# Row maxima sent to the second attention pass by small matmuls and a copy; expert units one in four steps; head transposes behind them

## The edit

The two blocks become one, and the early part is rearranged: the query tokens are taken from the key tokens (a reversed copy of one half) instead of being loaded and normalised apart; the root is taken on GpSimd by a power instead of on ScalarE; the bias's squares and exponentials alternate on ScalarE; 2 DMAs of the start are issued by ScalarE; the expert weights have 4 buffers instead of 8 and their last two loads come inside the steps; there are 4 bias buffers instead of 5. Tokens come and go in a layout that needs no rearranging. In the steps:

- The maxima of each head are turned by four matmuls of 128 columns, one for each 128 queries, straight onto partitions 96 and 97, and one ScalarE copy of 2 x 512 writes them to `qs`. There is no `mT` and no DMA. The contraction has 98 rows instead of 128.
- The second pass runs 6 steps behind the first, the exponential 8, the weighing 10.
- Expert units 0 and 1 have their first layers ahead of the steps; the others come one in four steps from step 3, the last gate at step 55. The splits of `w1` for experts 3 to 7 lie in steps 5, 13, 21, 29 and 37.
- All head transposes come behind the last unit, two a step from step 62 on.
- In the steps behind the last unit GpSimd adds the bias of 4 of 8 tiles instead of 5.
- `vu` has 9 columns a head instead of 32.

```diff
-        T_LAG, E_LAG, PV_LAG, MAX_AT = 8, 10, 12, 5
+    T_LAG, E_LAG, PV_LAG, MAX_AT = 6, 8, 10, 5
-        FILL = [0, 1, 2, 3, 4, 6, 7]
-        FIRST = [(-1, 0, 0, 0, 0, 1, 3)] + [(k, 0, 0, 0, 0, 1, 3) for k in FILL]
-        LATER = [(T_LAG + 2 + QT * i, 1, 1, 1, 2, 3, 6) for i in range(UNITS - len(FIRST))]
+    FIRST = [(-1, -1, -1, -1, -1, 4, 7), (-1, -1, -1, -1, -1, 5, 8)]
+    LATER = [(3 + 4 * i, 1, 1, 1, 2, 3, 5) for i in range(UNITS - len(FIRST))]
-        SPLIT_AT = [None, None, 0, 0, 0, 0, 4, 5]
+    HIGH_AT = [None, None, 0, 4, 12, 20, 28, 36]
+    SPLIT_AT = [None, None, 1, 5, 13, 21, 29, 37]
-        TURN_AT = [max(DOWN_AT[-1] + 1 + h, h * QT + OUT_AT + 2) for h in range(H)]
+    TURN_AT = [max(DOWN_AT[-1] + 2 + h // 2, h * QT + OUT_AT + 2) for h in range(H)]
-            return PATTERN[k % QT][n]
+        return (PATTERN if k + T_LAG < DOWN_AT[-1] else PATTERN_END)[k % QT][n]
```

```diff
 def turn_max(h, k):
     pe.wait_ge(s_mp, SPLIT * (h + 1))
...
-    nc.tensor.matmul(ps[rows, B_MAX, 0:P], m2[:, :, :].rearrange("p n t -> p (n t)"), ident_b[:, :],
-                     start=True, stop=True, tile_position=at).then_inc(s_mt, 1)
+    for t in range(QT):
+        mm = nc.tensor.matmul(ps[MROW:BROWS, B_MAX, t * P:(t + 1) * P], m2[:, :, t], ident_b[:, :],
+                              start=True, stop=True, tile_position=(0, MROW))
+    mm.then_inc(s_mt, 1)
 def copy_max(h):
     act.wait_ge(s_mt, h + 1)
-    if h >= 2:
-        act.wait_ge(s_mr[(h - 2) % ROWS], 16 * ((h - 2) // ROWS + 1))
-    if h < H - 1:
-        nc.scalar.copy(mT[:, h % 2, :], ps[0:MPART * QT, B_MAX, 0:P]).then_inc(s_mc, 1)
-    else:
-        nc.scalar.copy(last_mT[LM, :], ps[LM, B_MAX, 0:P]).then_inc(s_mc, 1)
+    if h >= ROWS:
+        act.wait_ge(s_t, 2 * QT * (h - ROWS + 1))
+    nc.scalar.copy(qs[MROW:BROWS, h % ROWS, :], ps[MROW:BROWS, B_MAX, :]).then_inc(s_mc, 1)
-def load_max(h):
-    sp.wait_ge(s_mc, h + 1)
-    if h >= ROWS:
-        sp.wait_ge(s_t, 2 * QT * (h - ROWS + 1))
-    sp.dma_start(qs[KM:P, h % ROWS, :].rearrange("n (t q) -> n t q", q=P),
-                 mT[:, h % 2, :]).then_inc(s_mr[h % ROWS], 16)
 def key_scores(k):
     h, t = divmod(k, QT)
-    if t == 0 and h < H - 1:
-        pe.wait_ge(s_mr[h % ROWS], 16 * (h // ROWS + 1))
-    elif t == 0:
-        pe.wait_ge(s_lone, 1)
-        pe.wait_ge(s_lm, 1)
-    rows = P if h < H - 1 else LM.stop
+    if t == 0:
+        pe.wait_ge(s_mc, h + 1)
 def join_max(h):
-    nc.vector.tensor_tensor(negmax[:, h % 2, :], negmax2[:, h % 2, 0, :], negmax2[:, h % 2, 1, :],
-                            ALU.min).then_inc(s_mn, 1)
+    nc.vector.tensor_reduce(negmax[:, h % 2, :], negmax2[:, h % 2, :, :], AX.X,
+                            ALU.min).then_inc(s_mn, 1)
```

The loads of the steps, in the order in which SyncE now issues them:

```diff
+load_bias(0)
+sp.wait_ge(s_p3, G)
+sp.dma_start(k_parts.rearrange("h d n t -> (h d) n t"), parts_k[:, :, :]).then_inc(s_pst, 16)
+for m in range(NPART):
+    store_q(m)
+load_bias(1)
+sp.wait_ge(s_pst, 16 * (NPART + 1))
+load_rows(1)
+sp.wait_ge(s_cc, 1)
+sp.dma_start(comb_dram, comb_rows[:, :]).then_inc(s_cst, 16)
+load_bias(2)
+load_rows(2)
+sp.wait_ge(s_cst, 16)
+load_comb(0)
+load_rows(3)
+load_bias(3)
+load_rows(4)
+load_comb(1)
+load_w1(2)
+for k in range(LAST):
+    if 1 <= k <= 2:
+        load_comb(k + 1)
...
```

More of the change, by code:

```diff
@@ L54, in fused_layer @@
     comb_dram = nc.dram_tensor("comb_rows", (E * QT, P), F32).ap()
+    STEPS = H * QT
+    T_LAG, E_LAG, PV_LAG, MAX_AT = 6, 8, 10, 5
+    OUT_AT = PV_LAG + QT - 1
+    Z_BUF, PT_BUF, ST_BUF = 4, 6, 3
+    V, G_ = "vector", "gpsimd"
+    PATTERN = [(G_, G_), (V, G_), (V, G_), (V, G_)]
+    PATTERN_END = [(V, G_), (V, G_), (V, G_), (V, G_)]
+    FIRST = [(-1, -1, -1, -1, -1, 4, 7), (-1, -1, -1, -1, -1, 5, 8)]
+    LATER = [(3 + 4 * i, 1, 1, 1, 2, 3, 5) for i in range(UNITS - len(FIRST))]
+    GATE_AT, UP_AT, TANH_AT, SILU_AT, TIMES_AT, WEIGHT_AT, DOWN_AT = zip(
+        *FIRST, *((k, *(k + lag for lag in lags)) for k, *lags in LATER))
@@ new lines, in fused_layer, with key_bank, before, is_step @@
+    adders = [adder(i) for i in range(2 * STEPS)]
+    moved = [adders[:i + 1].count(G_) for i in range(2 * STEPS)]
+    by_vector = [adders[:i + 1].count(V) for i in range(2 * STEPS)]
+    FOUR = STEPS - T_LAG + 1
+    def key_bank(k):
+        return 0 if k >= FOUR and (k - FOUR) % 2 == 0 else 2
+    def before(k):
+        return k - 1 if k < FOUR else k - 2
+    def is_step(k):
+        return 0 <= k < STEPS
+    def tiles_of(k, who):
+        return [i for i in (2 * k, 2 * k + 1) if adders[i] == who] if is_step(k) else []
@@ new lines, in head_at, with drain_weighs, units, gates @@
+    def head_at(k, at):
+        h, r = divmod(k - at, QT)
+        return h if r == 0 and 0 <= h < H else None
+    def drain_weighs(k):
+        first = last = k - PV_LAG
+        if k >= WEIGH_SOONER:
+            last += 1
+        if k > WEIGH_SOONER:
+            first += 1
+        return [i for i in range(first, last + 1) if is_step(i)] if k >= STEPS else []
+    def units(at, k):
+        return [u for u in range(UNITS) if at[u] == k]
+    def gates(k):
+        return sum(at < k for at in GATE_AT)
@@ L56, in fused_layer, with turns, out_bank, rows_count @@
+    def turns(k):
+        return sum(h * QT + MAX_AT <= k for h in range(H))
+    def out_bank(h):
+        return B_OUT if h < H - 1 else B_UP
+    def rows_count(h):
+        first = 2 * NPART if h % ROWS == 0 else 0
+        return 32 * (h // ROWS) + (16 * first if first else 32)
     with ExitStack() as ctx:
@@ new lines, in fused_layer @@
+        ffnT = sb("ffnT", [P, Q])
+        attn = sb("attn", [P, QT, D])
+        attnT = sb("attnT", [P, Q])
+        rsum = sb("rsum", [P, H, QT])
+        result = y[:, 0, :].rearrange("p (t c) -> p t c", t=QT)
+        stats = sb("stats", [P, KT, 6])
+        mv = sb("mv", [P, KT, 2])
+        veps = sb("veps", [P, KT])
+        rstd = sb("rstd", [P, KT])
+        mhalf = sb("mhalf", [P, KT])
+        warm = sb("warm", [P, 1])
+        r_sb = sb("r_sb", [P, E])
+        prio = sb("prio", [P, E])
@@ L89, in fused_layer @@
+        small = sb("small", [P, 7, QT, E])
+        sm1 = sb("sm1", [P, 6, QT])
         comb = sb("comb", [P, E, QT])
         comb_rows = sb("comb_rows_sb", [E * QT, P])
[L91 to L102, removed]
@@ L127, in fused_layer @@
[L127 to L131, removed]
+        comb_all = sb("comb_all", [P, E, Q])
+        x_keys = comb_all[:, 0:2, :].rearrange("p e t -> p (e t)").rearrange("p (t d) -> p t d", d=D)
+        xn = comb_all[:, 2:4, :].rearrange("p e t -> p (e t)").rearrange("p (t d) -> p t d", d=D)
+        resid = comb_all[:, 4:7, :]
+        wi = comb_all[:, 7, 0:3 * D]
@@ L133, in fused_layer @@
+        pT = sb("pT", [P, PT_BUF, 2, 512])
+        spare = pT[0:HC, :, :, :].rearrange("p b n c -> p (b n c)")
+        bump = [spare[:, c * REL:(c + 1) * REL] for c in range(NC)]
+        rel = spare[:, NC * REL:(NC + 1) * REL]
+        z = sb("z", [P, Z_BUF, 2, 512])
+        xT, xTq = z[:, 0, :, :], z[:, 1, 0, :]
         s_x = [sem(f"x_loaded{g}") for g in range(G)]
@@ new lines, in fused_layer @@
+        s_mp = sem("max_split_step")
+        s_mt = sem("max_transposed")
+        s_mc = sem("max_copied")
+        s_t = sem("key_scores_done")
+        s_da = sem("bias_added_by_vector")
+        s_mvd = sem("scores_moved")
+        s_ga = sem("bias_added_by_gpsimd")
+        s_e = sem("exp_done")
+        s_pv = sem("pv_done")
+        s_ev = sem("out_kept")
+        s_fT = sem("ffn_copied")
+        s_onef = sem("ones_row_ready")
+        s_ot = sem("out_transposed")
+        s_ft = sem("ffn_transposed")
@@ new lines, in fused_layer, with part @@
+        s_rs = sem("residual_summed")
+        s_rc = sem("sums_inverted")
+        s_an = sem("attn_normalised")
+        s_at = sem("attn_transposed")
+        s_atc = [sem(f"attnT_copied{n}") for n in range(2)]
+        s_gt = sem("gate_projected")
+        s_si = sem("sigmoid_done")
+        s_ml = sem("gated_done")
+        s_fi = sem("result_done")
+        s_out = sem("result_stored")
+        def part(j, n):
+            return parts_q[:, n, :] if j == 0 else parts_k[:, n, (j - 1) * 512:j * 512]
@@ L259, in weight @@
[L259 to L273, removed]
@@ new lines, in _ @@
+                for k in range(LAST):
+                    if 1 <= k <= 2:
+                        load_comb(k + 1)
+                    if k == 3:
+                        sp.dma_start(x_own[:, :, :], x_q).then_inc(s_own, 16)
+                        load_comb(4)
+                    if k == 7:
+                        load_w1(3)
+                        for e in range(5, E):
+                            load_comb(e)
+                        sp.dma_start(wg[:, :], w_gate).then_inc(s_late, 16)
+                        for n in range(2):
+                            sp.dma_start(bg[:, :, n, :],
+                                         b_gate.rearrange("(a p d) -> a p d", a=1, p=2)).then_inc(s_late, 16)
```

(185 more changed lines are left out.)

814 lines of the change are left out of this document (279 added, 535 removed).

## The computation

```python
xn = layernorm(x)                                   # x: (4, 1024, 128)
# attention: H = 16, HD = 8
k, v, q = split(xn @ w_in)
scores = einsum('bhqd,bhkd->bhqk', q, k) / sqrt(HD) + tisa_bias    # tisa_bias: sum of 21 bumps of (key - query), per head
attn = einsum('bhqk,bhkd->bhqd', softmax(scores), v)
a, g = split(attn @ w_gate + b_gate)
attn_out = a * sigmoid(g)
# experts: 8, hidden 256, top 2
topk_w, sel = top_k(softmax(xn @ router_w.T), 2)
h = einsum('td,eid->tei', xn, w1)
y = h[..., 256:] * silu(h[..., :256])
ffn = einsum('tei,ehi,te->th', y, w2, combine)
return x + attn_out + ffn
```

## Where the time went without the edit

| | us |
|---|---|
| median of 3 runs | 206.7 |
| lowest, highest run | 205.37, 219.15 |
| span of the profiled execution, slowest core | 203.5 |
| spans of the 8 cores in it | 200.2 to 203.5 |
| PE busy | 172.6 (85%) |
| VectorE busy | 168.6 (83%) |
| GpSimd busy | 140.7 (69%) |
| ScalarE busy | 135.7 (67%) |

### One profiled run, no edit

How to read it: one execution, slowest core, us unless ns; L and a number is a source line. 1 busy time by engine, 2 the same in 40 slices (tenths; PEclk the granted TensorE clock), 3 DMA queues, 4 the chain that set the end, 5 groups by cost and what they waited for, 6 DMA issues and landing times.

```text
span 203.5 us, 4615 instructions; the slowest of 8 cores (200.2 to 203.5 us)
## 1 busy us (share of the span) xinstructions
PE 172.6 (85%) x1573; PEld 87.9 (43%) x1573; DVE 168.6 (83%) x451; ACT 135.7 (67%) x213; POOL 140.7 (69%) x148
## 2 busy tenths in 40 slices
PE   4389958794943979999999999999999879779993
PEld 4353844461520434454444544444444324324562
DVE  5788886864860799999999999999899999999913
ACT  5794542410111486898888988889899797798921
POOL 8903957225840978899999999999898878882000
PEclk9958995899995799999999999999999999999999
DMA  4996249589996033415153251541523500000001
GB/s 113 183 328 236 56 100 282 70 189 245 242 208 208 14 95 95 133 55 180 30 166 120 69 180 31 166 138 58 183 87 108 175 9 4 0 4 0 3 0 53
DMA packets 10493, 23.48 MB, mean 115 GB/s; under 512 B 1496, under 2 KB 5372, under 8 KB 10342
## 3 DMA queue, kind: packets, MB, share of 16 engines
q1 hardware_dynamic: 10470, 23.19, 40.7%
HBM read 21.26 MB, written 1.65 MB: 113 GB/s over the span
## 4 chain that ended last, share of the span: by engine, by line
PE 47%; DMA 14%; DVE 12%; POOL 4%; issue 3%; SPq 2%; ACT 2%; POOLq 0%; DVEq 0%; ACTq 0%
PE ps L890 12%; PE ps L875 12%; PE ps L853 9%; DVE biased_s L1000 6%; DMA qs<-mT 6%; DMA comb_all<-comb_rows 5%; PE ps L272 4%; POOL z L820 3%; DMA k_parts<-parts_k 3%; DVE negmax L1008 2%; DVE z L1018 2%; PE ps L222 2%; PE ps L223 2%; PE ps L221 2%; PE ps L903 1%
## 5 line engine op out<-in xcount | busy, mean ns | idle before, releaser
L820 POOL TENSOR_TENSOR z<-st,bias 128x512 f32<-128x512 f32 x70 | 88.8, 1281 | 16.7 <-ACT st L1089 16.3
L1000 DVE CUSTOM_DVE_ANT_0 biased_s<-ps,bias 128x512 f32<-128x512 f32 x128 | 82.7, 685 | 17.9 <-PE ps L853 15.2
L1096 ACT ACTIVATE pT<-z 128x1024 f32<-128x1024 f32 x64 | 67.3, 1060 | 0.4 <-DVE z L1018 0.2
L1089 ACT COPY st<-ps 128x512 f32<-128x512 f32 x70 | 39.4, 584 | 25.1 <-PE ps L875 24.6
L853 PE MATMUL ps<-ks,qs 126*128 126x512 bf16 x128 | 42.5, 393 | 6.2 <-DVE negmax L1000 5.6
L875 PE MATMUL ps<-qs,ks 128*128 128x512 bf16 (+1 forms) x128 | 39.6, 391 | 6.9 <-DMA qs<-mT 6.2
L890 PE MATMUL ps<-pT,vu 128*32 128x128 f32 x1024 | 41.0, 278 | 0.0
L1018 DVE TENSOR_TENSOR z<-ps,bias 128x512 f32<-128x512 f32 x58 | 38.7, 686 | 1.2 <-PE ps L875 1.2
L890 PEld LDWEIGHTS ps<-pT,vu 128*32 128x32 f32 x1024 | 24.2, 109 | 16.5 <-issue 13.7
L264 POOL TENSOR_TENSOR y<-yu,comb_all 128x512 f32<-128x512 f32 x16 | 20.4, 1278 | 13.6 <-DMA comb_all<-comb_rows 13.0
L853 PEld LDWEIGHTS ps<-ks,qs 126*128 126x128 bf16 x128 | 11.5, 100 | 35.8 <-DVE negmax L1000 23.1
(11 more groups left out here) (121 smaller groups left out, 164.5 us busy)
## 6 DMA issues: line engine op xcount, KB each, us to landing
bias<-bias_rel SPq DMA_DIRECT2D x16, 704.0 KB, 5.5
ks<-k_parts SPq DMA_DIRECT2D x15, 144.0 KB
bias<-w1T SPq DMA_DIRECT2D x4, 512.0 KB, 10.0
comb_all<-comb_rows SPq DMA_DIRECT2D x8, 256.0 KB, 11.3
qs<-q_parts SPq DMA_DIRECT2D x15, 72.0 KB
w2s<-w2T SPq DMA_DIRECT2D x1, 1024.0 KB, 9.6
k_parts<-parts_k SPq DMA_DIRECT2D x1, 768.0 KB, 6.0
x_keys<-x_k SPq DMA_DIRECT2D x2, 256.0 KB, 5.4
```

The costliest lines, as they stand in the source:

```text
L820: nc.gpsimd.tensor_tensor(z[:, k % Z_BUF, n, :], st[:, at % ST_BUF, :], bias[:, (k // QT) % BIAS_BUF, off:off + Q], ALU.add).then_inc(s_ga, 1)
L1000: nc.vector.tensor_tensor_reduce(biased_s[:, n, :], ps[:, n, :], bias[:, h % BIAS_BUF, off:off + 512], -1.0, HIGHEST, ALU.add, ALU.min, ne ...
L1089: nc.scalar.copy(st[:, at % ST_BUF, :], ps[:, key_bank(i // 2) + i % 2, :]).then_inc(s_mvd, 1)
L1096: nc.scalar.activation(pT[:, k % PT_BUF, :, :], z[:, k % Z_BUF, :, :], ACT.Exp).then_inc(s_e, 1)
```

## Measured

Run time went up by 6.4%.

The changed kernel takes 218.45 us (median of 4 runs, 216.77 to 219.62) against 206.03 us for the kernel before beside it: a ratio of 1.0644, 95% interval 1.0558 to 1.073. It is slower by 12.4 us where 17 us less were forecast.

A forecast was written before the change was run, and what follows sets the result against it. PE was taken to set the pace: step 6 at 42 us, 58 steps of 2.16 us (125 us) to 167 us, a 20 us tail to a 187 us span, plus 2 us: 189 us, range 184 to 196.

The forecast's parts named there:

- The step that failed: Steps from step 6: PE sets the pace, 8.49 us per four steps or 2.12 a step, taken as 2.16.
- The GpSimd term: Heads with a split, every other up to the tenth: adds, weighting and split make GpSimd tight at 9.05 us.
- The start: Early steps: second pass could start near 39 us; step 6 taken at 42 us, a middle case.
- way to a slower kernel: Whole kernel: GpSimd paces PE at 9.6 us a head, early loads stall until 50 us; 211 us, slower, chance 0.02.
- the combine weights: Start: their broadcast loads may hold up the second pass; one ended at 50.91 us, PE needs the first at step 7.
- The transfer of the maxima: Before head 0's second pass: the 2 KB transfer, 12.95 us in the chain of waits, goes.
- The extra small matmuls: Each head on PE: three more small matmuls to turn the maxima add perhaps 0.2 us a head.
- What follows the first pass: Tail: 21 us before, loses two steps of lag and gains the late head transposes, giving 20 us.

## Review

### Why the prediction was wrong

The forecast was 189 us, faster, with PE setting a pace of 2.16 us a step; the time was 218.45 us, slower than the 206.03 of the kernel before.

**Main cause: the order of lags and units, not the work.** The change moved two things against each other: the second pass came to 6 steps behind the first instead of 8, and the expert units' gates came to step 3 of a head's steps 0 to 3, with the down projection 5 steps behind, instead of step 2 and 6 behind. With both put back and all the rest of the change kept, the kernel took 207.02 us, 11.4 us less, and the ratio to the kernel before fell from 1.0644 to 1.0092. A head (four steps) with an expert unit in it then took 8.59 us, as against 9.40 in the changed kernel, 10.35 where GpSimd also has a split of `w1` in it, and 8.49 in the kernel before. Either one put back alone gave nothing: 218.14 us with the lags, 218.87 us with the units.

**The step that failed was to take 8.49 us a head as PE's sum, and to carry that sum over.** It was PE's sum, busy 8.49 of 8.49 us, only because in the old order PE waited for no other engine. The prediction said that PE sets the pace and added 0.04 us a step for small matmuls and GpSimd; the trace shows 2.48 us a step from step 9 to the end of the first pass (59.1 to 195.6 us, 55 steps), 0.32 over the 2.16, which makes 18 us. The first three of these steps took 9.0 us with the granted clock at 0.52, 2.5 us over; the other 15 fell in the 52 steps from 68.1 us on, nearly all at a clock of 1.00. The first-pass scores have two PSUM banks, so a step takes about what the busier of PE and VectorE needs in that step. By intervals of the trace (first pass 0.43 us, second 0.54, weighing 0.57, layer 0.69, down projection 0.86, turned maxima 0.25; VectorE 0.61 a maximum and 0.60 another operation) the four steps of a head need 3.1, 2.45, 1.54 and 2.23 us, 9.3 in sum, where 9.40 was measured in the heads without a split, and in heads of either kind with lags of 8 or with the splits shortened. The waits of VectorE and PE, seen in turn in the head read (0.47 us for VectorE; 0.25 and 0.22 us for PE), fit this reading, and so does the kernel with the units alone put back, whose up and down projections lie in different steps: its heads without a split took 8.72 to 9.14 us. The sum by the busier engine is an estimate and comes out high: it gives 9.6 us with lags of 8, where 9.40 was measured, and 8.95 us for the order before, where 8.49 was measured; a step borrowing from its neighbour would explain that and was not tested.

**The GpSimd term was right in kind and mis-sized.** The prediction counted 9.05 us of GpSimd work in a head with a split (without the two 0.2 us instructions that split the maxima) and let it raise the pace by next to nothing. Measured was 10.35 us a head, as the split stands in the queue ahead of the weighting that the down projection waits for. Four of the splits shortened to 32 columns gave 213.5 us, 5 us less. The split was counted as work where it had to be counted as delay. With lags of 8 alone put back the same splits cost nothing at 9.40 us a head, and with lags and units put back two heads with one split took 17.53 us (122.40 to 139.93), 0.35 us more than two without.

**The start came 10.6 us later than assumed.** The prediction put step 6 at 42 us, so step 9 at 48.5; they came at 47.3 and 59.1. Three things lie in this, and no run tells what each was worth. PE waited 4.33 us for the key rows of head 1 (before 43.66 us); the prediction had that only in its way to a slower kernel. It waited 2.37 us for the combine weights, which the prediction named: the broadcast for unit 2 landed at 56.72 us, as the store before it alone took 5.55 us, with the DMA engines 93% busy from 30 to 40 us. And the prediction left out PE's clock, though the kernel before had granted clocks of 0.66 from 30 to 40 us and 0.83 from 60 to 80. The changed kernel in its start (columns as in the table of busy times above):

```profile
30.00:40.00 10.00, 5.21 (x10) 1.64 (x10) 8.32 (x27) 1.40 (x4) 1.65 (x3) 0.60 0.93 247
40.00:50.00 10.00, 6.34 (x17) 2.30 (x18) 5.28 (x15) 2.13 (x4) 1.54 (x2) 0.50 0.68 209
50.00:60.00 10.00, 7.63 (x23) 3.75 (x22) 4.67 (x13) 2.73 (x4) 7.74 (x9) 0.84 0.88 288
60.00:70.00 10.00, 10.00 (x68) 3.80 (x67) 6.55 (x19) 6.69 (x10) 7.55 (x8) 0.52 0.59 176
```

The granted clock was at half, 1.2 of 2.4 GHz, for most of 30 to 70 us, with PE busy for 5.21 of the first 10 us and 6.34 of the next, and again behind the wait of 2.37 us before 58.16. A step's weighing took 1.04 us at 62.23 and 0.62 in the later heads. The Trainium skill knows the same two levels ("TensorE: Matmul & The Clock Gate", section "What's actually happening"); the trace agrees, with 0.50 from 40 to 50 us and 1.00 from 80 us on.

**What was right.** The transfer of the maxima went from the chain of waits, and the start did become earlier: the second pass began at 48.2 us instead of 64.5, and step 9 of the first pass 6.2 us sooner than before. The extra small matmuls were put at 0.2 us a head; in the run with lags and units put back a head took 0.10 us more than in the kernel before. What follows the first pass was put at 20 us and took 19.3. The prediction's strongest way to a slower kernel, GpSimd pacing PE at 9.6 us a head with a start stalled until 50 us, gave 211 us. It came near in pace and in the start, but not in the cause: in a head without a split GpSimd was busy for only 7.83 of 9.40 us, and where it held PE it did so by the order in its queue. Being slower had a chance of 0.02.

**What stays open.** In the two runs with lags of 6 and the down projection a step later (226.75 us, 9.74 us a late head; 221.59 us, 9.88, with the weighting behind the split of the maxima) GpSimd's queue is what PE waits for. How the lag of 6 makes it so was read from the order in the traces, and no run cleared it with the lag of 6 kept. Nor was it tried whether a third PSUM bank for the first pass would break the lockstep: all eight banks are in use.

Even in the old order the earlier start brought no gain: 207.02 us, where the kernel before took 204.71 beside it. By the first pass of the profiled executions, the run with lags and units put back was 4.9 us ahead of the kernel before at step 12, 3.6 at step 40 and 1.4 at its end; its last 24 steps hold five down projections of expert units, and those of the kernel before one. Behind the first pass it took 24.2 us against 21.1. That makes its span 1.7 us longer; none of these parts was isolated.

### What to carry to other kernels

In a pipeline whose engines run within a step of each other, add up what each engine has to do in each step, not over the whole round, and look at which work falls into the same step. A period in which one engine is busy for 100% is the pace only of the order it was measured in. An instruction that others wait for should not stand in an in-order queue behind bulk work that is due later, and shortening the lags of a pipeline moves all these places at once, so lags and the places of side work are to be set together.

### What the runs showed of the hardware

- Two edits, each worth nothing alone (-0.3 and +0.4 us), gave -11.4 us together.
- A waiting PE can cost twice. In the run with the down projection alone one step later PE waited 1.65 us for the split maxima before 83.10 us, and was busy for 0.90 of the two us from 82 to 84. The granted clock was 0.81, 0.50 and 0.84 in the three stretches of 2 us from 82 on, and the ten weighing matmuls at 83.39 took 1.06 us instead of 0.60. Behind the next wait, 1.03 us before 94.48, the clock stayed at 1.00.
- Cores of one execution differ. In the changed kernel's, step 12 began about 8 us sooner on core 1 than on core 3: PE was busy for 10.00 of the ten us from 40 to 50 us there, against 6.34. From step 20 on both took the same 9.40 and 10.35 us a head, and the time is the slower core's.
- With 9 columns of weights instead of 32 the 1024 small matmuls of the weighing took 279 ns each, as before (278), and their weight loads 91 ns instead of 109; 16 of them still took 0.56 us.
- ScalarE's copy of 2 x 512 took 578 ns, nearly that of 128 x 512 (588 ns), while one of 128 x 128 took 265 ns: here the length of a row counts, not the number of rows.
